# Putting vb into PSUM and reordering den, o_norm, x_hi, o's power and h_lo in a two-layer graph kernel

### What does this kernel compute?

```python
# layer 0, for each of 32 graphs, x: (256, 512)
q = einsum('c,bcn->bn', wq, x);  k = einsum('c,bcn->bn', wk, x)
scores = leaky_relu(q[:, None, :] + k[:, :, None], 0.01)
att = softmax(scores, axis=-1)
agg = einsum('bcn,bmn->bcm', x, att)
x = layernorm(x + relu(einsum('oc,bcm->bom', adj, agg) + bm[None, :, None]))
# layer 1, h = x, causal mask = adj
z_l, z_g, v = (einsum('bnd,ed->bne', x, W) for W in (W_lang, W_grav, W_V))
zn  = z_l / norm(z_l)
A_l = maximum(zn @ zn.T, 0) * not_eye
A_g = exp(-dist2(z_g) / (2 * sigma**2)) * not_eye
K   = w_l * row_stochastic(A_l * adj) + (1 - w_l) * row_stochastic(A_g * adj)
x   = layernorm(x + einsum('bnd,ed->bne', K @ v, W_O))
```

### What does the change do?

vb of every pair but the first is written to PSUM banks 6 and 7 in turn, and t_product waits for the last att in place of the t rows. On ScalarE both x_hi tiles stand ahead of the eight agg tiles. On VectorE den 1 to 5 follow the statistics of o, then come the first half of o's norm, den 6, the second half, and den 7. On GpSimd x_lo stands ahead of o's power, and h_lo waits until the four t_lo are done.

```diff
--- before.py
+++ after.py
@@ -154,6 +154,10 @@
         def k_bank(pair):
 
             return 7, (4 if pair < 2 else 2)
+
+        def vb_of(pair, g):
+
+            return vb[:, g % 2, :] if pair == 0 else bank[6 + g % 2][:]
 
         def h_of(pair):
 
@@ -423,7 +427,7 @@
                     if k == 0:
                         wait(pe, s["o_done"], 4 * p)
                         if l0:
-                            pe.wait_ge(s["t_done"], 2 * q + 2)
+                            pe.wait_ge(s["att_done"], 8 * q + 8)
                     tiles = slice(2 * j, 2 * j + 2)
                     for c in range(OC):
                         rows = slice(j * O + c * P, j * O + (c + 1) * P)
@@ -571,7 +575,7 @@
                 act.wait_ge(s["ab_done"], 2 * q + j + 1)
                 act.wait_ge(s["uv_done"], q + 1)
                 wait(act, s["att_done"], 8 * q + g - 1)
-                act.activation(vb[:, g % 2, :], b_row[:, j, :], ACT.Copy, scale=v_col[:, j, n:n + 1])\
+                act.activation(vb_of(q, g), b_row[:, j, :], ACT.Copy, scale=v_col[:, j, n:n + 1])\
                    .then_inc(s["vb_done"], 1)
 
             def att_hi_tile(q, g):
@@ -707,10 +711,11 @@
                             if g == after:
                                 z_hi_tile(i + 1)
                     z_hi_tile(7)
+                    if new:
+                        x_hi_tile(0)
+                        x_hi_tile(1)
                     for k in range(8):
                         agg_tile(q, k)
-                        if new and k in (1, 3):
-                            x_hi_tile(k // 2)
                     for k in range(4):
                         relu_tile(q, k)
                 else:
@@ -931,7 +936,7 @@
                 dve.wait_ge(s["vb_done"], 8 * q + g + 1)
                 wait(dve, s["att_lo_done"], 8 * q + g - 1)
                 dve.scalar_tensor_tensor(out=att[:, g % 2, :], in0=a_row[:, j, :], scalar=u_col[:, j, n:n + 1],
-                                         in1=vb[:, g % 2, :], op0=ALU.mult, op1=ALU.max)\
+                                         in1=vb_of(q, g), op0=ALU.mult, op1=ALU.max)\
                    .then_inc(s["att_done"], 1)
 
             def y_add_tile(q, k):
@@ -1170,12 +1175,14 @@
                     z_lo_tile(7)
                     den(q, 0)
                     o_stats()
-                    den(q, 1)
-                    den(q, 2)
-                    den(q, 3)
-                    o_norms()
-                    for k in range(4, 8):
+                    for k in range(1, 6):
                         den(q, k)
+                    if p > 0:
+                        o_norm(p - 1, 0)
+                    den(q, 6)
+                    if p > 0:
+                        o_norm(p - 1, 1)
+                    den(q, 7)
                     for k in (0, 2):
                         y_add_tile(q, k)
                         y_stat_tile(q, k)
@@ -1281,14 +1288,14 @@
                         n = (g // NC, g % NC)
                         pool.tensor_tensor(att_lo[:, n[0], n[1], :], att[:, g % 2, :], att_hi[:, n[0], n[1], :],
                                            ALU.subtract).then_inc(s["att_lo_done"], 1)
-                if p >= 1:
-                    o_power(p - 1)
                 if new:
                     wait(pool, s["wx_mm"], 8 * r)
                     for j in range(0 if at(p, -2) else 2):
                         pool.wait_ge(s["x_hi_done"], 2 * r + j + 1)
                         pool.tensor_tensor(x_lo[:, j], x_in[:, j], x_hi[:, j], ALU.subtract)\
                             .then_inc(s["x_lo_done"], 1)
+                if p >= 1:
+                    o_power(p - 1)
                 if l0 and p > -2:
                     pool.wait_ge(s["xr_loaded"], 16 * (q + 1))
                     for k in (1, 3):
@@ -1307,6 +1314,7 @@
                     wait(pool, s["sl_done"], p)
                     pool.tensor_tensor(r_l[:], sq_lc[:], exponent[:], ALU.pow).then_inc(s["r_l_done"], 1)
                     if l0:
+                        pool.wait_ge(s["t_lo_done"], 4 * p + 4)
                         for k in range(4):
                             h_lo_tile(q, k)
 
```

### What did one profiled run look like?

How to read it: one execution, slowest core, us unless ns; L and a number is a source line. 1 busy time by engine, 2 the same in 40 slices (tenths; PEclk the granted TensorE clock), 3 DMA queues, 4 the chain that set the end, 5 groups by cost and what they waited for, 6 DMA issues and landing times.

```text
span 1138.7 us, 19658 instructions
## 1 busy us (share of the span) xinstructions
PE 1050.9 (92%) x7189; PEld 703.3 (62%) x7189; DVE 916.0 (80%) x2318; ACT 660.0 (58%) x1267; POOL 411.2 (36%) x340
## 2 busy tenths in 40 slices
PE   7888998989899898998989899898989989899996
PEld 5565757475575756657575575747657575665663
DVE  5776989878788887888878798887878788787856
ACT  2657575656656565565656657565665656556522
POOL 0325345251533515253251534415153351523300
PEclk9999999999999999999999999999999999999998
DMA  7020404113140221403114140311404013030211
GB/s 277 1 75 1 112 1 107 43 38 111 38 112 1 64 86 38 111 5 109 37 38 112 38 112 1 104 45 38 111 34 115 1 55 95 37 75 11 65 37 38
DMA packets 85232, 72.05 MB, mean 63 GB/s; under 512 B 64144, under 2 KB 64656, under 8 KB 83088
## 3 DMA queue, kind: packets, MB, share of 16 engines
q1 hardware_dynamic: 85136, 70.79, 21.0%
HBM read 21.50 MB, written 16.78 MB: 34 GB/s over the span
## 4 chain that ended last, share of the span: by engine, by line
PE 36%; DVE 32%; issue 14%; ACT 9%; POOL 1%; ACTq 0%; POOLq 0%; DVEq 0%
PE bank L250 10%; PE bank L251 10%; PE bank L252 10%; DVE att L933 8%; DVE o L891 4%; DVE h L963 4%; PE bank L334 4%; DVE t_lo L1064 3%; DVE o_stat L877 3%; ACT z_hi L651 3%; DVE z_lo L1038 2%; ACT vb L574 2%; DVE xw_lo L905 2%; DVE a_l L1097 2%; DVE neg_gs L1081 1%
## 5 line engine op out<-in xcount | busy, mean ns | idle before, releaser
L1282 POOL TENSOR_TENSOR att_lo<-att,att_hi 128x512 f16<-128x512 f32 x128 | 160.9, 1262 | 464.4 <-ACT att_hi L580 460.3
L250 PE MATMUL bank<-xw_hi,att_hi 128*128 128x257 f16 x512 | 140.5, 274 | 12.2 <-ACT agg_t L599 8.5
L250 PE MATMUL bank<-ht_hi,z_hi 128*128 128x256 f16 x512 | 144.3, 282 | 0.0
L251 PE MATMUL bank<-ht_lo,z_hi 128*128 128x256 f16 x512 | 143.9, 281 | 0.0
L252 PE MATMUL bank<-ht_hi,z_lo 128*128 128x256 f16 x512 | 143.3, 280 | 0.0
L933 DVE SCALAR_TENSOR_TENSOR att<-a_row,u_col,vb 128x512 f32<-128x512 f32 x128 | 136.9, 1079 | 5.1 <-ACT vb L574 2.6
L252 PE MATMUL bank<-xw_hi,att_lo 128*128 128x257 f16 x512 | 139.5, 272 | 0.0
L251 PE MATMUL bank<-xw_lo,att_hi 128*128 128x257 f16 x512 | 139.2, 272 | 0.0
L1038 DVE TENSOR_TENSOR z_lo<-bank,z_hi 128x512 f16<-128x512 f32 x128 | 87.9, 687 | 51.3 <-ACT z_hi L651 51.3
L599 ACT ACTIVATE agg_t<-bank,den_inv 128x256 f32<-128x256 f32 x128 | 53.9, 473 | 106.1 <-DVE den_inv L898 106.1
L580 ACT ACTIVATE att_hi<-att 128x512 f16<-128x512 f32 x128 | 80.1, 626 | 56.0 <-DVE att L933 52.5
(11 more groups left out here) (175 smaller groups left out, 2752.9 us busy)
## 6 DMA issues: line engine op xcount, KB each, us to landing
x_in<-in_x SPq DMA_DIRECT2D x16, 1024.0 KB, 5.3
x_res<-x_in SPq DMA_DIRECT2D x16, 1024.0 KB, 5.1
out_y<-o SPq DMA_DIRECT2D x32, 512.0 KB, 2.8
agg_t<-in_wl SPq DMA_DIRECT2D x4, 256.0 KB, 3.3
y<-in_wg SPq DMA_DIRECT2D x1, 1024.0 KB, 9.5
o<-in_wv SPq DMA_DIRECT2D x1, 1024.0 KB, 11.7
h<-in_woT SPq DMA_DIRECT2D x1, 1024.0 KB, 13.8
att<-in_adjT SPq DMA_DIRECT2D x1, 256.0 KB, 3.9
```

Of the source, the lines that this page charges most:

```text
L250: pe.matmul(dst, ah, bh, start=(i == 0 and first), stop=False, skip_group_check=skip)
L251: pe.matmul(dst, ah, bl, start=False, stop=False, skip_group_check=skip)
L1282: pool.tensor_tensor(att_lo[:, n[0], n[1], :], att[:, g % 2, :], att_hi[:, n[0], n[1], :], ALU.subtract).then_inc(s["att_lo_done"], 1)
```

### How fast was the old version?

| | us |
|---|---|
| median of 3 runs | 1140.22 (1139.4 to 1140.89) |
| the profiled execution, own time | 1140.47 |
| its span | 1138.7 |
| PE busy | 1050.9 (92%) |
| DVE busy | 916.0 (80%) |
| ACT busy | 660.0 (58%) |
| POOL busy | 411.2 (36%) |

### Faster or slower?

The edit saved 7.4% of the run time.

| | before | after |
|---|---|---|
| median, us | 1140.1 (4 runs) | 1056.29 (1054.62 to 1057.68, 4 runs) |
| ratio to before | 1 | 0.9264 (95% interval 0.9248 to 0.928) |
| span of the profiled execution, us | 1138.7 | 1056.0 |
| mean granted clock of TensorE | 0.975 | 0.991 |
| one step in the middle, us | 68.02 | 61.46 |

The account below looks back on a forecast made before the run. The prediction took TensorE, busy for 92% of the span, to bound the kernel. Waits of 35.3 and 8.5 us plus 14 x 1.7 = 24 us of clock gave 68 us off, so 1072 us, range 1056 to 1098 us.

Parts of the forecast that it names:

- the wait of the agg transposes: TensorE, att stage: the transposes of agg wait until 514.6 us; 35.3 us over the kernel, taken as gone.
- the wait of an att product for its agg tile: TensorE, att stage: an att product waits because den 1 stands behind o's statistics; 8.5 us over the kernel, taken as gone.
- the granted clock behind the longer wait: TensorE after the transposes' wait: clock 0.78 over 3.5 us and 0.83 over 5.5 us; 1.7 us per step, 14 steps, 24 us.
- The prediction's step: VectorE: den 4 and 5 ahead of o's norms meet the transposes' first need while TensorE is still in its products.
- shortens nothing by itself: VectorE, att stage: att falls well below 1.66 us with vb in PSUM, but TensorE has no gap there to shorten.
- The wait for xw_lo: TensorE's 13.6 us of waits stay: it arrives earlier, but VectorE is freed of h_lo's contention before them.
- The way to slower: x_lo starts no earlier than 508.8 us, power 4.4 us later, third transpose some 2 us: 28 us, 1168 us; slower 0.04.

### Why was the prediction right about the time and wrong about two of its causes?

**The main cause.** The change takes 84 us (1140.1 to 1056.29 us) off the kernel, most of it because the den operations on VectorE are done before TensorE wants the agg tiles that follow them. TensorE no longer stands idle ahead of an att product and of the agg transposes, nor runs at a lower granted clock behind the longer wait. Two parts bring this about, each by ending a collision of VectorE with GpSimd: vb in PSUM (att 739 ns in place of 1079 ns), and x_hi and x_lo moved ahead (a tile of o's norm 538 ns in place of 1275 ns). On the kernel before, vb in PSUM alone gave 1089.13 us, and x_hi and x_lo ahead alone gave 1096.79 us. Taken back alone in the changed kernel, they cost 19 and 14 us (1075.23 and 1070.26 us). The third part is h_lo held back on GpSimd: without that the changed kernel took 1064.53 us, so it is worth 8 us. The new order on VectorE is not a cause of what was measured. Alone it gave 1123.74 us, but the changed kernel with the old order took 1054.27 us, with the same step of 61.46 us.

Counted from the start of a step, the timelines say when den 4 starts and when the first transpose does:

| kernel | den 4, us | transposes, us | us in all |
|---|---|---|---|
| before | 34.04 | 34.75 | 1140.1 |
| x_hi and x_lo ahead alone | 31.95 | 32.68 | 1096.79 |
| vb in PSUM alone | 31.67 | 32.39 | 1089.13 |
| after, VectorE's order put back | 29.56 | 30.66 | 1054.27 |
| after | not behind the norms | 30.65 | 1056.29 |

The first line and the last come from these rows, in the steps that start at 479.86 and 449.24 us:

```profile
513.90 0.35 DVE L898 RECIPROCAL den_inv<-bank 128x1 f32<-128x1 f32 x4
514.61 2.89 PE L334 MATMUL bank<-ident,agg_t 128*128 128x128 f32 x16 [2.62 <-ACT agg_t L599]
...
479.89 2.02 PE L338 MATMUL bank<-ident,agg_t 128*128 128x128 f32 x16
```

The two parts move den 4 by 2.09 and 2.37 us, and together by 4.48 us, which is about their sum. At 30.66 us the transposes follow their last att product directly, so no more can be had there. That is why the order, which would help later still, has nothing left to do. The table also accounts for the steps: x_hi and x_lo ahead move the transposes by 2.07 us, vb in PSUM by 2.36 us, and each of them alone also keeps the clock up (1.64 us). This gives 3.71 and 4.00 us, and the steps got shorter by 3.71 and 4.01 us. The clock can be won back only once, so the two parts together give less than 43 and 51 us.

**Where TensorE's time was lost: right, but undersized.** The prediction named the wait of the agg transposes (35.3 us over the kernel), the wait of an att product for its agg tile (8.5 us), and the granted clock behind the longer wait. All are gone. The two waits are longer than listed, since the idle time in a row counts from the modelled end of the matmul ahead: in the step that starts at 547.88 us the list has 2.73 and 0.60 us, while from start to start of the matmuls 2.89 us are lost ahead of the transposes and 0.76 us ahead of the sixth att product.

**The clock: cause right, size too large.** The prediction took 14 steps at 1.7 us, 24 us in all. In the kernel before 11 steps lost the clock. They took 1.4 to 1.7 us more than the step of 66.38 us that kept it, 17 us in all. That the clock hangs on the wait was shown by filling the wait: with 22 matmuls there whose result is thrown away, and VectorE unchanged, the mean clock was 0.991 in place of 0.975 and the time 1126.22 us, 14 us less. The means of 0.78 and 0.83 behind the wait are mixtures of two levels, 1.2 and 2.4 GHz: matmuls of 256 columns started 0.21 us apart, and then 0.11 us apart.

```profile
518.79 0.42 PE L251 MATMUL bank<-ht_lo,z_hi 128*128 128x256 f16 x1
519.00 0.42 PE L252 MATMUL bank<-ht_hi,z_lo 128*128 128x256 f16 x1
...
519.50 0.27 PE L252 MATMUL bank<-ht_hi,z_lo 128*128 128x256 f16 x1
519.61 0.27 PE L250 MATMUL bank<-ht_hi,z_hi 128*128 128x256 f16 x1
```

The Trainium skill, "TensorE: Matmul & The Clock Gate", Part 1, gives these two states for the gate and says that an idle engine gets the lower one. The distances of 0.21 and 0.11 us agree.

**What ends the wait: wrong.** The prediction's step was that the new order puts den 4 and 5 ahead of the norms and so takes the wait away. The order alone left 29.0 us of the 35.3 us, and all of the 8.5 us: den 7 stays behind two norm tiles that meet x_lo (4.02 us for the two), and the second half of the transposes waits 2.2 us. The 35.3 us go with the earlier end of the att stage and with x_lo out of the way of o's norm, and the 8.5 us go with vb in PSUM, which alone left no wait there.

**What vb in PSUM is worth: wrong.** The prediction said that VectorE's gain in the att stage "shortens nothing by itself", because TensorE has no gap there. By itself it shortened the kernel by 51 us. TensorE did have small gaps in that stage, of 0.14 and 0.28 us a step, but most of the gain lay later: o's statistics, norms and den stand behind the last z_lo on the same engine, and that z_lo came 2.4 us earlier in its step (21.19 in place of 23.57 us).

**The wait for xw_lo: mis-sized.** The prediction left its 13.6 us as they were, setting TensorE's earlier arrival off against VectorE's gain from h_lo. They fell to 6.9 us, and with h_lo no longer held back on GpSimd they were 13.6 us again and the kernel took 1064.53 us. So this term, put at nothing, is worth 8 us, which is half of the 16 us by which 1072 us was too high.

**How near the number was.** The measured 1056.29 us lie only 0.3 us inside the lower end of the range of 1056 to 1098 us, and one of the four executions lay below it. The terms missed in both directions: the clock was taken too large, the waits and xw_lo too small. Per step 68.02 - 61.46 = 6.56 us were saved, and 2.89 + 0.76 + 0.42 (the small gaps) + 1.64 (clock) + 0.65 (h_lo) = 6.36 us of it is accounted for; the forecast had 2.6 + 0.7 + 1.7 = 5.0 us. Over the kernel, an estimate from these numbers and 13 such steps gives 53 us for the waits and gaps (forecast 43.8), 17 us for the clock (forecast 24) and 8 us for h_lo (forecast 0). That is 78 of the 84 us; the rest was not traced to a cause.

**The way to slower.** It was feared that x_lo would start no earlier and push o's power back by 4.4 us, and den 6 and 7 with it. With vb in PSUM the att stage ends early enough for x_lo to run right behind the last att_lo, and o's norm starts as soon as den 5 is done. Even without vb in PSUM, x_lo ahead made the norms later but so much shorter (1.92 us in place of 5.54 us for four tiles) that den 4 came 2.09 us earlier.

**The collisions.** In the kernel before, an att with both inputs in SBUF that started while att_lo was running took 1.66 us and others 0.73 us, 1079 ns in the mean. With one input in PSUM it took 0.74 us there too. The Trainium skill, "SBUF — State Buffer", section "Who interferes with whom", says that a VectorE instruction with two inputs in SBUF contends with a GpSimd instruction that reads SBUF, and that one with a single SBUF input outside the 2-port modes does not; the runs agree. The same section says that tensor_scalar can run in such a mode and then contend. This agrees too: o's norm had a mean of 1275 ns where it met x_lo, and 542 ns with x_lo moved ahead of it.

### What carries over to other kernels?

An engine's gain in a stage where the bottleneck hardly waits can still shorten the kernel, if what the bottleneck waits for later stands behind that stage on the same engine; follow the chain back in order before writing such a gain off. Ask of each long operation on VectorE what GpSimd ran beside it: moving one operand to PSUM, or moving GpSimd's work to beside operations of VectorE that it does not slow, gave 51 and 43 us here, each alone (o's statistics took 2.45 us with and without x_lo beside them), while changing the order around a slow operation gave 16 us alone and nothing on top of the rest. A wait of TensorE may cost its clock as well: read the granted clock behind it, and count the waits from the start of one matmul to the start of the next.

### What was not expected of the hardware?

- The clock did not fall in proportion to the wait. With 1.57 us of wait ahead of the transposes (vb in PSUM alone) every whole step in the middle kept 1.00, at 64.0 us. With 2.6 to 2.7 us, 11 of 13 such steps of the kernel before fell to 0.97 or 0.98, yet two kept 1.00, that at 615.91 us among them, with the same wait of 2.73 us. With 2.23 us in the middle of the transposes, in the kernel with the new order alone, the steps took turns. Why the same wait had two outcomes stays open. Two whole steps with the new order alone:

```profile
406.81:472.76 65.95, 61.86 (x444) 41.88 (x443) 55.76 (x141) 40.84 (x78) 26.22 (x21) 1.00 0.24 64
472.76:540.20 67.44, 63.54 (x444) 42.77 (x443) 55.95 (x142) 40.91 (x78) 26.26 (x21) 0.97 0.22 64
```

- GpSimd gained from ending the collision too: att_lo had a mean of 1262 ns beside att with both inputs in SBUF and 1160 ns afterwards, and ScalarE wrote vb to PSUM in 681 ns against 710 ns to SBUF.
- The changed kernel with VectorE's order put back had a median 2 us lower than the changed kernel, though their runs overlap (1053.14 to 1055.68 and 1054.62 to 1057.68 us). Their steps in the middle are the same. In the profiled executions one early step, from about 80 to 140 us, took 58.70 us with the old order and 60.65 us with the new one, with a mean clock of 1.00 against 0.94. Whether the order of that first step is the cause was not tried.
